# Decays kept in PSUM, scan inputs all on GpSimd, and attention scores computed once per query and once per key from stacked parts, in a two-layer decoder

## The edit

The decays go to two PSUM banks, one buffer in place of two, with the reset of the state written as a zero decay at the first token of a sequence (1024 elements a step, no gap). GpSimd makes the inputs of every step, from rows of B that go through HBM and are spread over the partitions by DMA. For the attention, Q and K are split into a rounded high part and the rest, written to HBM, and read back stacked: a head's 16 numbers in two parts fill 64 partitions, so that one product gives the full precision and the two heads of a pair have 128 partitions. The scores are computed twice: with the queries on the partitions, only for their maxima, and with the keys on the partitions, where the maxima are added by products with selected rows; the exponentials of these need no transpose. The maxima of four pairs are turned together. The keys are no longer masked, and the load of the weights WKV waits for the last score of the stage.

```diff
+        decays = ctx.enter_context(nc.psum_tensor("decays", [P, 1024], F32))
+        bank += [decays[:, 0:512], decays[:, 512:1024]]
...
+        PX = PRT[:, 0:2 * 3 * S].rearrange("p (a n) -> p a n", a=2)
+        MX = sb("MX", [P, 2, 2 * GP])
+        MXR = sb("MXR", [P, 2, 3, 32])
+        MR = sb("MR", [P, 2, 2 * P], BF16)
+        LESS = sb("LESS", [96, 96], BF16)
...
-        DBU = scan_mem[:, 0:2 * KD * SEG].rearrange("p (g l) -> p g l", l=SEG)
-        ST = scan_mem[:, 2 * KD * SEG:4 * KD * SEG].rearrange("p (g l) -> p g l", l=SEG)
+        DBU = scan_mem[:, 0:2 * KD * 2 * S].rearrange("p (a n) -> p a n", a=2)
+        scratch = DA[:].rearrange("p a g l -> p (a g l)")
+        ST = scratch[:, 0:KD * 2 * S].rearrange("p (g l) -> p g l", l=S)
+        QSR = [w[:].rearrange("p (a u j q) -> p a u j q", a=2, u=2, j=2)[:, a] for w in (
+            QST0, over("QST1", "QK", [P, 2 * GP * S], F32R)) for a in range(2)]
+        KSR = [w[:].rearrange("p (a u n) -> p a u n", a=2, u=2)[:, a] for w in (
+            over("KST0", "sqj", [P, GP * S], F32R), over("KST1", "DA", [P, GP * S], F32R, KD * 2 * S)) for a in range(2)]
...
+        DAP = decays[:].rearrange("p (g l) -> p g l", l=S)
...
+            def split_out(c, n, tile, part):
+                sp.dma_start(parts[n].rearrange("(k p) w t -> w p k t", k=KD)[part, :, :, c * 512:c * 512 + 512],
+                             tile[:, :, c * 512:c * 512 + 512]).then_inc(ev("parts%d" % c), 16)
...
+            def b_row(i):
+                if i >= 2:
+                    sp.wait_ge(ev("dbu"), 2 * (i - 1))
+                sp.dma_start(BROW[:, i % 2, :], rows_b[i:i + 1, :].broadcast_to([P, TOK])
+                             ).then_inc(ev("brow%d" % (i % 2)), 16)
+            def stacks(v):
+                if v >= 4:
+                    sp.wait_ge(ev("st_mm"), 4 * (v - 3))
+                b, us = v // 4, slice(2 * (v % 4), 2 * (v % 4) + 2)
+                q, k = (parts[n].rearrange("(u j d) w t -> j (d w) u t", j=2, d=HD)[:, :, us, b * S:(b + 1) * S]
+                        for n in range(2))
+                for j in range(2):
+                    for rep in range(2):
+                        row = 64 * j + 32 * rep
+                        sp.dma_start(QSR[v % 4][row:row + 32, :, j, :].bitcast(F32), q[j]
+                                     ).then_inc(ev("stack%d" % (v % 2)), 16)
+                        for w in range(2):
+                            sp.dma_start(KSR[v % 4][row + w:row + 32:2, :, :].bitcast(F32), k[j, rep::2]
+                                         ).then_inc(ev("stack%d" % (v % 2)), 16)
...
+            for c in range(2):
+                sp.wait_ge(ev("hi"), 4 * c + 2)
+                split_out(c, 0, QHI.bitcast(F32), 0)
+                sp.wait_ge(ev("lo"), 4 * c + 2)
+                split_out(c, 0, QT, 1)
+                sp.wait_ge(ev("hi"), 4 * c + 4)
+                split_out(c, 1, KHI.bitcast(F32), 0)
+                sp.wait_ge(ev("lo"), 4 * c + 4)
+                split_out(c, 1, KT, 1)
+                sp.wait_ge(ev("parts%d" % c), 16 * 4)
+                sp.wait_ge(ev("zero"), c + 1)
+                if c == 1:
+                    sp.wait_ge(ev("dt_sum"), KD)
+                stacks(2 * c)
+                stacks(2 * c + 1)
+            for s in range(0, 2 * NS, 2):
+                if s // 2 + 2 < NS:
+                    b_row(s // 2 + 2)
+                if s // 2 + 4 < NPAIR // 2:
+                    stacks(s // 2 + 4)
+            sp.wait_ge(ev("st_mm"), 2 * NPAIR)
...
+            def low_parts(c, hi, raw, dst, n):
                 cs = slice(c * 512, c * 512 + 512)
                 for k in range(KD):
...
+                    pool.wait_ge(ev("hi"), 4 * c + n + k + 1)
+                    pool.tensor_tensor(dst[:, k, cs], raw[:, k, cs], hi[:, k, cs].bitcast(F32), ALU.subtract
+                                       ).then_inc(ev("lo"), 1)
...
+            for c in range(2):
+                low_parts(c, QHI, QT, QLO, 0)
+                low_parts(c, KHI, KT, KLO, 2)
+            def scan_inputs(m):
+                i, half = m // 2, m % 2
+                if half == 0:
+                    pool.wait_ge(ev("brow%d" % (i % 2)), 16 * (i // 2 + 1))
+                if m >= 2:
+                    pool.wait_ge(ev("scan"), CREDIT + m - 1)
+                cs = slice(half * 512, half * 512 + 512)
                 pool.tensor_tensor(
-                    DBP[:, :, 1:].rearrange("p (k b) l -> p k b l", k=KD),
-                    DTU[:, :, 512:].rearrange("p k (b l) -> p k b l", b=2),
-                    BROW.rearrange("p (b l) -> p b l", b=2).unsqueeze(1).broadcast_to([P, KD, 2, S]), ALU.mult
-                ).then_inc(ev("dbu_p"), 1)
+                    DBU[:, half].rearrange("p (k n) -> p k n", k=KD), DTU[:, :, cs],
+                    BROW[:, i % 2, cs].unsqueeze(1).broadcast_to([P, KD, 512]), ALU.mult
...
-            for i in range(NS):
-                if i + 1 < NS:
-                    key_rows(2 * i + 3)
-                sum_states(2 * i)
-                if i + 1 < NS:
-                    scan_inputs(i + 1)
-                sum_states(2 * i + 1)
+            pool.wait_ge(ev("parts1"), 16 * 4)
+            own(pool.memset(QSR[2][64:, :, 0, :].bitcast(F32), 0.0))
+            own(pool.memset(QSR[3][64:, :, 0, :].bitcast(F32), 0.0))
+            own(pool.memset(QSR[2][0:64, :, 1, :].bitcast(F32), 0.0))
+            pool.memset(QSR[3][0:64, :, 1, :].bitcast(F32), 0.0).then_inc(ev("zero"), 1)
+            for m in range(2 * NS):
+                sum_states(m)
+                if m + 2 < 2 * NS:
+                    scan_inputs(m + 2)
...
+            def high_parts(c):
+                cs = slice(c * 512, c * 512 + 512)
+                for n, dst, raw in ((0, QHI, QT), (2, KHI, KT)):
+                    for k in range(KD):
+                        act.wait_ge(ev("qk_raw"), 4 * c + n + k + 1)
+                        act.activation(dst[:, k, cs], raw[:, k, cs], ACT.Copy).then_inc(ev("hi"), 1)
...
             def decay(m):
-                half = m % 2
-                act.wait_ge(ev("scan"), CREDIT + m - 1)
-                act.wait_ge(ev("dt_ready"), 3)
+                half, i = m % 2, m // 2
+                act.wait_ge(ev("scan"), CREDIT + m)
                 for k in range(KD):
-                    ins = act.activation(DA[:, half, 2 * k:2 * k + 2, 1:],
-                                         DT[:, k, half * 512:half * 512 + 512].rearrange("p (b l) -> p b l", b=2),
-                                         ACT.Exp, scale=A2[:, k, m // 2:m // 2 + 1])
+                    ins = act.activation(DAP[:, 2 * k:2 * k + 2, 1:],
+                                         DT[:, k, half * 512:half * 512 + 512].rearrange("p (b l) -> p b l", b=2)[:, :, 1:],
...
+            def max_parts(g, j):
+                if j == 0:
+                    act.wait_ge(ev("mx"), GP * (g + 1))
+                    act.activation(MXR[:, :, :, 0:2 * GP], MX[:].unsqueeze(2).broadcast_to([P, 2, 3, 2 * GP]), ACT.Copy
+                                   ).then_inc(ev("mr"), 1)
+                act.wait_ge(ev("t_mm"), 3 * g + j + 1)
+                act.activation(MR[0:96, g % 2, :], bank[0][0:96, 0:2 * P], ACT.Copy).then_inc(ev("mr"), 1)
+            def exponentials(s):
+                act.wait_ge(ev("st_mm"), 2 * s + 1)
+                if s >= 2:
+                    act.wait_ge(ev("o_mm"), s - 1)
+                act.activation(PX[:, s % 2, 0:2 * S], bank[KT0_BANK][:], ACT.Exp).then_inc(ev("exp0"), 1)
+                act.wait_ge(ev("st_mm"), 2 * s + 2)
...
+            decay(0)
+            for j in range(3):
+                max_parts(0, j)
+            act.wait_ge(ev("parts1"), 16 * 4)
+            for s in range(NPAIR):
+                turnover = s % GP == GP - 1 and s // GP + 1 < NGRP
+                if turnover:
+                    max_parts(s // GP + 1, 0)
+                exponentials(s)
+                if turnover:
+                    max_parts(s // GP + 1, 1)
+                if s + 1 < 2 * NS:
+                    decay(s + 1)
+                if turnover:
+                    max_parts(s // GP + 1, 2)
...
+            def queries_keys(i):
                 dve.wait_ge(ev("qk_mm0"), i + 1)
-                cs = slice(i // 2 * 512, i // 2 * 512 + 512)
-                dve.scalar_tensor_tensor(QT[:, i % 2, cs], bank[i][:], cq[:, 0:1], SBC[:, cs], ALU.mult, ALU.mult
-                                         ).then_inc(ev("q_raw"), 1)
+                c, w, k = i // 4, i // 2 % 2, i % 2
+                cs = slice(c * 512, c * 512 + 512)
...
-            for i in range(4):
-                queries(i)
+            dve.wait_ge(ev("dt_relu"), 4)
+            dve.memset(DAP[:, :, 0:1], 0.0)
+            for i in range(8):
+                queries_keys(i)
...
+            def maxima(n):
+                u = n % GP
+                dve.wait_ge(ev("s_mm"), 2 * n + 1)
```

(178 more changed lines are left out.)

228 lines of the change are left out of this document (66 added, 162 removed).

## The program it belongs to

```python
q = _bitlinear(x, w_q).reshape(B, S, H, D).transpose(0, 2, 1, 3)
k = _bitlinear(x, w_k).reshape(B, S, H, D).transpose(0, 2, 1, 3)
v = _bitlinear(x, w_v).reshape(B, S, H, D).transpose(0, 2, 1, 3)
attn = jnp.einsum('bhsd,bhtd->bhst', q, k) / np.sqrt(D).astype(np.float32)
causal = jnp.tril(jnp.ones((S, S), dtype=bool))
attn = jnp.where(causal[None, None], attn, NEG_INF)
attn = jax.nn.softmax(attn, axis=-1)
out = jnp.einsum('bhst,bhtd->bhsd', attn, v)
...
def step(state, inp):
    d, b, c, u = inp
    dA = jnp.exp(d[..., None] * A)
    state = state * dA + (d * u)[..., None] * b[:, None, :]
    y = jnp.einsum('bdn,bn->bd', state, c)
    return (state, y)
```

## Where the time went without the edit

| what | value |
| --- | --- |
| time, median of 3 runs | 488.13 us (486.76 to 496.15) |
| span of the profiled execution, slowest core | 487.7 us |
| spans of the 8 cores in it | 481.2 to 487.7 us |
| busy VectorE, TensorE, ScalarE, GpSimd | 384.3, 388.3, 261.5, 222.4 us |
| first scan starts, last scan starts | 63.3 us, 270.3 us |
| VectorE busy from 120 to 240 us | 119.83 of 120 us |
| GpSimd, ScalarE busy from 120 to 240 us | 83.82, 71.07 us |
| TensorE busy from 120 to 240 us, granted clock | 93.46 us, 0.74 to 0.87 |
| DMA from 65 to 255 us | 0 to 2 GB/s |

### Profiler output for the unedited kernel

The page is one execution under the profiler, slowest core; times in us unless marked ns, Lnnn a source line. Parts: engine busy times, 40 slices in busy tenths (PEclk is TensorE's granted clock), DMA queues, the critical chain, the costliest instruction groups (busy, mean ns, idle before and its releaser), DMA issues.

```text
span 487.7 us, 6271 instructions; the slowest of 8 cores (481.2 to 487.7 us)
## 1 busy us (share of the span) xinstructions
PE 388.3 (80%) x2107; PEld 292.7 (60%) x2107; DVE 384.3 (79%) x626; ACT 261.5 (54%) x577; POOL 222.4 (46%) x157
## 2 busy tenths in 40 slices
PE   5998577778987777677777619688868999899997
PEld 2443366666876666565666405457645978786675
DVE  2789779999999999999999997889997232553422
ACT  2749576554666555656555113879943532572321
POOL 8256987767766666776675570005810000000000
PEclk9889969777777878889988567889999878899999
DMA  8600000000000000000002200220077824000000
GB/s 231 220 1 1 0 0 1 1 0 1 1 2 0 0 2 0 1 0 2 0 1 64 111 0 0 88 87 0 0 233 210 270 66 172 1 1 1 0 1 11
DMA packets 4178, 21.75 MB, mean 45 GB/s; under 512 B 681, under 2 KB 1714, under 8 KB 2866
## 3 DMA queue, kind: packets, MB, share of 16 engines
q1 hardware_dynamic: 4146, 21.35, 13.6%
HBM read 21.22 MB, written 0.13 MB: 44 GB/s over the span
## 4 chain that ended last, share of the span: by engine, by line
DVE 50%; PE 31%; issue 7%; ACT 5%; POOL 4%; DMA 2%; SPq 0%; DVEq 0%; ACTq 0%; POOLq 0%
PE bank L1220 27%; DVE scan_mem L947 25%; DVE PROD L956 7%; DVE mx L929 4%; DVE XN L840 2%; DMA CTXP<-ctxT_dram 2%; POOL QK L387 1%; POOL QTO L380 1%; DVE stats L814 1%; ACT UD L673 1%; DVE rm L1062 1%; ACT PROD L642 1%; POOL QK L381 1%; PE bank L1564 1%; DVE XN L1037 1%
## 5 line engine op out<-in xcount | busy, mean ns | idle before, releaser
L404 POOL TENSOR_TENSOR Y<-Y,PROD 128x1024 f32<-128x1024 f32 x32 | 75.5, 2360 | 30.5 <-DVE PROD L956 30.5
L553 ACT ACTIVATE PR<-bank,mx 128x256 f32<-128x256 f32 (+1 forms) x128 | 46.9, 420 | 60.3 <-DVE mx L929 60.3
L947 DVE TENSOR_TENSOR_SCAN scan_mem<-DA,QTC 128x1028 f32<-128x1028 f32 x16 | 68.4, 4276 | 0.1
L1220 PE MATMUL bank<-BC,SEL 128*128 128x512 bf16 x64 | 28.6, 449 | 40.9 <-DVE PROD L956 37.6
L1220 PEld LDWEIGHTS bank<-ATTN,PT 128*128 128x128 f32 x384 | 55.4, 216 | 7.5 <-issue 7.2
L947 DVE TENSOR_TENSOR_SCAN scan_mem<-DA,scan_mem 128x1028 f32<-128x1028 f32 x16 | 59.5, 3719 | 0.0
L1220 PE MATMUL bank<-ATTN,PT 128*128 128x17 f32 x384 | 54.0, 268 | 6.2 <-DVE XN L966 6.2
L393 POOL TENSOR_TENSOR QTC<-DTU,QTC 128x1024 f32<-128x1024 f32 x16 | 37.8, 2363 | 34.6 <-DVE scan_mem L947 34.5
L1220 PE MATMUL bank<-sqj,QK 128*128 128x256 f32 (+1 forms) x128 | 40.0, 401 | 7.6 <-ACT PR L553 7.4
L562 ACT ACTIVATE PT<-bank 128x256 f32<-128x256 f32 x64 | 31.4, 491 | 27.1 <-PE bank L1355 26.8
L572 ACT ACTIVATE DA<-UD,A 128x512 f32<-128x512 f32 x64 | 42.8, 726 | 4.4 <-POOL DTU L423 4.4
(11 more groups left out here) (304 smaller groups left out, 858.3 us busy)
## 6 DMA issues: line engine op xcount, KB each, us to landing
WEA<-we_dram SPq DMA_DIRECT2D x4, 768.0 KB, 9.4
QK<-wkv_dram SPq DMA_DIRECT2D x1, 2048.0 KB, 7.6
WQ<-wq_dram SPq DMA_DIRECT2D x1, 2048.0 KB, 8.2
UD<-wo_dram SPq DMA_DIRECT2D x1, 2048.0 KB, 8.4
X<-x_dram SPq DMA_DIRECT2D x1, 1024.0 KB, 7.2
QK<-w_dram SPq DMA_DIRECT2D x1, 1024.0 KB, 11.0
CF<-cf_dram SPq DMA_DIRECT2D x1, 1024.0 KB, 12.0
CP<-cp_dram SPq DMA_DIRECT2D x1, 1024.0 KB, 15.0
```

Of the source, the lines that this page charges most:

```text
L404: pool.tensor_tensor(ys, ys, PROD[:, m % 2].rearrange("p (k b) l -> p k (b l)", k=KD), ALU.add).then_inc(ev("y_acc"), 1)
L553: ins = act.activation(PR[:, u % 2, j, 0:nk * P], sbank[:, j * S:j * S + nk * P], ACT.Exp, bias=mx[:, u % 4, j:j + 1])
L947: dve.tensor_tensor_scan(ST.rearrange("p g l -> p (g l)"), DA[:, m % 2].rearrange("p g l -> p (g l)"), (DBU, DBP)[m % 2].rearrange("p g l ...
L1220: return pe.matmul(o, l, r, start=start, stop=stop)
```

## Timing with the edit

Run time went down by 1.0%.

The changed kernel takes 483.16 us (median of 5 runs, 482.95 to 487.83), the kernel before on the same chip 488.13 us (486.76 to 496.15). The ratio is 0.990, with a 95% interval from 0.9874 to 0.9926: five microseconds less, beyond the uncertainty, within 2%. The forecast was 482 us. The total is right; most of the terms it was added up from are not. In some executions the cores of one die had a lower granted clock than those of the other and the time was longer; a ratio with an interval leaves these out, a median holds every execution, and of the five executions with the maxima turned in one part only one, of 483.5 us, would be left.

What follows compares the result with a forecast made beforehand. VectorE's list of work was taken to bound the stage where scan and attention run side by side. The sum was 488 - 19 - 4 + 10 + 7 = 482 us, range 463 to 504 us.

Steps and rivals of the forecast that it cites:

- the turn of the maxima: Shared stage: turning the maxima every four pairs runs through three engines in a circle; 1 us for each of seven, 7 us.
- VectorE set the loop before: Stage where scan and attention run side by side: VectorE has no idle time, so its list, 6.93 us a step, sets the length.
- GpSimd with two operations of 2.36 us a step: Shared stage: GpSimd's 4.72 us a step fits under VectorE's 6.3 us, so it does not become the limit.
- I count 4 us: Scan: decays in PSUM may relieve it of a read from SBUF; 4 us counted of a possible 10 us.
- The same elements to scan, to multiply and to reduce: 19 us less: VectorE's scan steps: the input product goes, the other work stays; 32 x 0.60 = 19 us less.
- the strongest way to a slower time: TensorE: scores computed twice, held behind each read-out, add 0.8 us to 32 steps, giving 508 us; slower by over 2%: 0.26.
- My estimate is 10 us: Ahead of the first scan: five maxima first, Q and K parts written to HBM and read back, partly hidden; 10 us added.

## Looking back

### Why the scan became fast: GpSimd and VectorE exclude each other

The scans before were not evenly slow. Their timeline with GpSimd's:

```profile
63.33 3.05 DVE L947 TENSOR_TENSOR_SCAN scan_mem<-DA,scan_mem 128x1028 f32<-128x1028 f32 x1
...
76.04 2.37 POOL L404 TENSOR_TENSOR Y<-Y,PROD 128x1024 f32<-128x1024 f32 x1
76.67 3.89 DVE L947 TENSOR_TENSOR_SCAN scan_mem<-DA,scan_mem 128x1028 f32<-128x1028 f32 x1
78.37 2.47 POOL L413 TENSOR_SCALAR sqj<-QK,own 128x256 f32<-128x256 f32 x1
82.36 2.36 POOL L404 TENSOR_TENSOR Y<-Y,PROD 128x1024 f32<-128x1024 f32 x1 [1.51 <-DVE PROD L956]
82.53 4.34 DVE L947 TENSOR_TENSOR_SCAN scan_mem<-DA,QTC 128x1028 f32<-128x1028 f32 x1
```

What counts for a scan is the operation that GpSimd has already begun when the scan starts. The scan at 82.53 us overlaps such an addition for 2.19 us, the one at 76.67 us for 1.74 us, the one at 63.33 us an input product for 0.89 us. Taken off, 2.15, 2.15 and 2.16 us are left, and the same sum gives 2.15 to 2.16 us for all 32 scans, on each of the 8 cores. So a scan whose two sources both lie in SBUF did nothing while such an operation ran on GpSimd. It goes the other way too: the key mask at 78.37 us takes 2.47 us on record and ends at 80.84 us, just after the scan (80.56 us), while one that met no scan took 0.48 us.

The Trainium skill, "SBUF — State Buffer", section "SBUF: two separate sides", says that VectorE with two SBUF inputs and a GpSimd operation that reads SBUF contend for a port pair, which is an exclusive lock: whichever "starts first gets the pair for the whole instruction; the other fully blocks". The trace agrees, with 2.15 to 2.16 us left after every overlap, and so do the first two experiments below.

### Experiments

The first four kernels ran on one chip beside the kernel before, which took 504.0 us there; the last two on another, where it took 502.6 us. What is slower for the changed kernel there is mainly the part behind the loop (on the second of these chips 228.8 us from the last scan on in place of 213.9, and from 320 us on a granted clock of 0.80 in place of 0.96); its loop is the same, 5.77 us a step. Times are therefore compared inside a group, and steps (of the slowest core, if nothing is said) with each other.

**The additions left out, in the kernel before.**

```diff
-                pool.tensor_tensor(ys, ys, PROD[:, m % 2].rearrange("p (k b) l -> p k (b l)", k=KD), ALU.add
-                                   ).then_inc(ev("y_acc"), 1)
+                pool.memset(cpool[:], 0.0).then_inc(ev("y_acc"), 1)
...
```

> The kernel before with GpSimd's 32 additions of the products left out (each is a 2-element memset; the output then lacks the scan's states). Theory A, a scan with both sources in SBUF stands still while GpSimd runs an operation with two SBUF sources: all 32 scans come down from 3.05 to 4.46 us to 2.15 us plus what still overlaps with GpSimd's input products, so the mean is under 2.4 us, and the kernel takes 425 to 450 us, where TensorE, busy 10.4 us of each pair of steps, begins to limit. Theory B, the scan's time is its own (its operands' places or values): the scans stay at 3.9 and 4.3 us and the time at 485 to 488 us.

Measured, one run: 451.0 us against 504.0. VectorE's groups from 70 to 220 us:

```profile
L955 DVE TENSOR_TENSOR PROD<-scan_mem,bank 128x1024 f32<-128x1024 f32 x29 | 35.0, 1208 | 0.0
L946 DVE TENSOR_TENSOR_SCAN scan_mem<-DA,scan_mem 128x1028 f32<-128x1028 f32 x15 | 34.3, 2287 | 0.0
L946 DVE TENSOR_TENSOR_SCAN scan_mem<-DA,QTC 128x1028 f32<-128x1028 f32 x15 | 34.3, 2286 | 0.0
```

Theory A holds: with decays still in SBUF a scan takes 2.29 us once GpSimd is out of the way, and the key masks take 0.48 us each where they had 2.33 us. A step is 5.11 us. Two things in it were off: VectorE, busy 129.2 of 130 us, still sets the pace and not TensorE, and 451.0 us lies just above the 425 to 450 us expected, on a chip where the kernel before is slower as well. The time lies at 0.895 of the kernel before.

**Decays in SBUF, in the changed kernel.**

```diff
-        DAP = decays[:].rearrange("p (g l) -> p g l", l=S)
+        DAP = SBC.rearrange("p (g l) -> p g l", l=S)
...
-                dve.tensor_tensor_scan(ST.rearrange("p g l -> p (g l)"), decays[:], DBU[:, m % 2], 0.0,
+                dve.tensor_tensor_scan(ST.rearrange("p g l -> p (g l)"), SBC, DBU[:, m % 2], 0.0,
```

> The changed kernel with its decays in SBUF in place of two PSUM banks (one buffer, no gaps, everything else as changed). Theory A, the scan stands still while GpSimd runs: GpSimd works 4.71 us on end behind each read-out, the scan starts 1.1 us into it, so it takes 2.15 + 3.6 = 5.75 us, a step 1.22 + 1.10 + 5.75 = 8.1 us in place of 5.77, and the kernel about 555 us (535 to 570). Theory B, a second read from SBUF costs a fixed amount: a scan takes 4.05 us as the mean before, a step 6.4 us, the kernel 500 to 505 us. Theory C, the place of the decays doesn't matter and TensorE hides it: 483 us.

Measured: 531.9 us, ratio to the kernel before 1.054 (1.039 to 1.068); a step is 6.68 us. The timeline:

```profile
183.05 2.37 POOL L507 TENSOR_TENSOR Y<-Y,PROD 128x1024 f32<-128x1024 f32 x1
183.13 4.43 DVE L1015 TENSOR_TENSOR_SCAN DA<-ATTN,scan_mem 128x1024 f32<-128x1024 f32 x1
185.36 4.36 POOL L497 TENSOR_TENSOR scan_mem<-DTU,QTC 128x1024 f32<-128x1024 f32 x1
```

The scan waits for the addition, until 185.42 us, and then runs 2.14 us to 187.56; the input product, issued meanwhile, waits for the scan and takes 4.36 us. The mechanism is that of theory A, but its size was wrong (531.9 us is under the 535 to 570 us expected), as I let only VectorE wait: a scan pays for one operation of GpSimd and not for both (3.87 us in the mean, not 5.75), and GpSimd pays for the rest (its input product 4.14 us in the mean, not 2.36). Theory B's 4.05 us are near the mean by chance: the scans lie between 2.28 and 4.43 us. So, everything else as changed, the move to PSUM takes a step from 6.68 to 5.77 us, and the changed kernel without it is slower than the kernel before.

**The product with V in bf16, in the changed kernel.**

```diff
-        V = ATTN[:, 0:2176].rearrange("p (t h d) -> p t h d", t=T, h=H)
+        V = ATTN[:, 0:1088].bitcast(BF16).rearrange("p (t h d) -> p t h d", t=T, h=H)
...
-        PX = PRT[:, 0:2 * 3 * S].rearrange("p (a n) -> p a n", a=2)
+        PX = PRT[:, 0:3 * S].bitcast(BF16).rearrange("p (a n) -> p a n", a=2)
```

> The changed kernel with the exponentials and V in bf16 for the product with V (a coarser result of the attention): 192 products in one pass each where there were 384 records, 2.5 us of TensorE's work a step by the mean of 316 ns, now under 1.2 us. Theory A, TensorE's work sets the steps of the loop: a step falls from 5.77 to 4.8 to 5.1 us, until GpSimd's 4.71 us limits, and the kernel takes 455 us (448 to 465). Theory B, GpSimd, VectorE or the turn of the maxima through three engines sets the steps: 478 to 483 us.

Measured: 481.7 us, ratio to the kernel before 0.952 (0.938 to 0.966); the changed kernel stands at about 0.99. The row of the product in it:

```profile
L1276 PE MATMUL bank<-ATTN,PRT 128*128 128x17 bf16 x192 | 10.5, 177 | 1.3 <-ACT PRT L664 1.3
```

10.5 us where 384 passes had 66.1 us. A step falls to 5.06 us, as theory A said; TensorE is busy 82.9 of 120 us, at a granted clock of 0.74 in place of 0.67, so that fewer passes and more clock act together here. The 455 us expected with it were missed: 0.7 us less in each of 31 steps is 22 us, on a chip where the other parts take longer, and the 481.7 us alone would fit the range of theory B. It is the step that decides between the two. Ordinary steps are now 4.44 us, VectorE's own list, but every fourth is still up to 8.09 us. So TensorE's work, at the clock it was granted, set the ordinary steps, and the turn of the maxima is a cost of its own.

**The second half's parts written behind the first stack, in the changed kernel.**

```diff
...
+            parts_out(0)
+            sp.wait_ge(ev("parts0"), 16 * 4)
+            sp.wait_ge(ev("zero"), 1)
+            stacks(0)
+            parts_out(1)
+            stacks(1)
+            sp.wait_ge(ev("parts1"), 16 * 4)
+            sp.wait_ge(ev("zero"), 2)
+            sp.wait_ge(ev("dt_sum"), KD)
+            stacks(2)
+            sp.wait_ge(ev("s_mm"), 5)
+            stacks(3)
...
```

> The changed kernel with another order in the DMA issuing queue alone: the second half of Q and K is written to HBM behind the first stack of loads and not behind the second. Theory A, the queue's time of 0.6 us for each of a stack's 12 DMAs is on the path to the first scan, because the writes wait behind 24 of them: the first scan starts at 82 to 85 us in place of 89.5, and the kernel is 4 to 7 us faster than the changed one, 476 to 479 us. Theory B, moving the data or TensorE and ScalarE set the start: the first scan at 88 to 90 us, 483 us.

Measured: 496.8 us (494.1 to 499.0), ratio to the kernel before 0.984 (0.970 to 0.998). The first scan starts at 84.1 us, the median of 8 cores, against 89.0 us in the changed kernel, in both of its profiles; the step stays at 5.77 us. On its slowest core the first of the second half's writes is issued at 57.1 us in place of 68.8, and the first scan stands at

```profile
83.44 2.28 DVE L1021 TENSOR_TENSOR_SCAN DA<-decays,scan_mem 128x1024 f32<-128x1024 f32 x1
```

So the order in the queue is worth 5 us of the start, as theory A said. In time it isn't resolved: the interval holds 0.99. The three stacks ahead of the first scan, 3 x 7.4 = 22 us of issuing, stay; a start with fewer DMAs was not tried.

**The changed kernel again**, as the yardstick of the second group.

> The changed kernel as it is, as the yardstick of this group of runs: its first scan at 89.5 us and a step of 5.77 us as in its first profile, and 0.99 of the time of the kernel before on the same chip.

Measured: 498.3 us (496.2 to 501.1) against 502.6 (502.3 to 504.7), first scan at 90.1 us and 5.77 us a step, as in the first profile; the quotient of the medians is 0.991.

**The maxima turned in one part, in the changed kernel.**

```diff
-                    act.activation(MXR[:, :, :, 0:2 * GP], MX[:].unsqueeze(2).broadcast_to([P, 2, 3, 2 * GP]), ACT.Copy
-                                   ).then_inc(ev("mr"), 1)
-                act.wait_ge(ev("t_mm"), 3 * g + j + 1)
+                    act.activation(MXR[:, :, 0, 0:2 * GP], MX[:], ACT.Copy).then_inc(ev("mr"), 1)
+                act.wait_ge(ev("t_mm"), g + 1)
...
-                if turnover:
-                    max_rows(s // GP + 1, 1)
...
-                if turnover:
-                    max_rows(s // GP + 1, 2)
...
```

> The changed kernel with the maxima of four pairs turned as one bf16 part in place of three (8 of 12 products with the identity, both subtractions and two of three copies to SBUF fall away; the rounded maxima shift a query's exponentials and their sum alike). Theory A, the passage of the maxima from ScalarE to TensorE and back three times, in both engines' fixed order, makes every fourth step long: the seven long steps fall from 7.86 us to 5.5 to 6.5 us, and the kernel is 10 to 16 us faster than the changed one of this group. Theory B, the long steps come from the single wait for the maxima of all four pairs, which stays: they stay above 7.3 us, and the kernel is less than 4 us faster.

Measured: 486.0 us (483.5 to 493.2) against 498.3 (496.2 to 501.1) for the changed kernel, 12.3 us less; no run of the one is as long as the shortest of the other. The six long steps fall from 7.86 to 6.68 us in the mean, a little over what was expected. Two of the steps behind a turn grow in exchange, from 5.07 to 6.70 us. All steps together have a mean of 5.44 us, which makes the loop 10 us shorter. Theory A holds in the main: the passages of the maxima between the two engines cost, but a part of the long step stays with one passage.

### Why the prediction was right, and where it was not

The forecast of 482 us met 483.2 us, and that was luck: the loop gained 28.1 us where 16 were forecast (19 for the removed product and 4 for PSUM, less 7 for the turns of the maxima), the start lost 26.2 us where 10 were, and the two misses cancelled.

That VectorE set the loop before, and that GpSimd with two operations of 2.36 us a step would not set it after: right. VectorE was busy 119.8 of 120 us before, and GpSimd is busy 94.1 of 120 us after.

"I count 4 us" for the decays in PSUM: this is the step that failed, by far. The scan fell from 4.00 to 2.28 us in the mean, 55 us over 32 steps. It wasn't a somewhat quicker read but the end of an exclusion. While GpSimd ran an operation on SBUF, a scan with two SBUF sources stood still; every one of the 32 scans before is 2.15 us plus what was left of the GpSimd operation under way when it started. With GpSimd's additions left out and the decays still in SBUF, scans took 2.29 us; with the decays moved back to SBUF alone, the changed kernel took 531.9 us on a chip where the kernel before took 504.0, and a step of its loop 6.68 us in place of 5.77. The varying durations, 3.05 to 4.46 us for one shape, stood in the trace of before.

"The same elements to scan, to multiply and to reduce: 19 us less": the removed product was priced rightly by its record, 0.60 us a step, but the list of 6.33 us left after it was 4.61 us in truth, because of the scan.

TensorE, named only as the strongest way to a slower time with 0.8 us more a step from scores computed twice, did become the limit, but not for that reason: its busy time for a step went from 5.20 to 5.36 us only, as the transposes of the exponentials fell away. It was VectorE's list that sank beneath it. VectorE's list could run at 4.44 us a step, the loop runs at 5.77, so the waits return 41 of the 69 us that (6.68 - 4.44) x 31 gives. With the product with V in bf16, which takes about 1.7 us of TensorE's records out of a step (the granted clock rose from 0.67 to 0.74 with it), the ordinary steps fell to 4.44 us and the kernel took 0.952 of the time of the kernel before. The turn of the maxima (for every four pairs they pass three times between ScalarE and TensorE) was put at 1 us a time, 7 us; six steps with it are 7.86 us long against 5.27 us for the others, 2.6 x 6 = 16 us, and with the maxima turned in one part in place of three the kernel took 486.0 us in place of 498.3 on the same chip.

"My estimate is 10 us" for what lies ahead of the first scan: it was 26.2 us. The estimate went by how long data takes to move (7.6 us for 2 MB), and left out how long many DMAs take to issue in one queue. A stack of Q and K for two pairs is 12 DMAs at 0.6 us. The second half's parts were complete at 60.2 us, but their writes stood behind two stacks until 68.8 us; of the 20.6 us from there to the first scan, 10.4 went into issuing the writes and the third stack, 5.9 into waiting for them to land, and 4.3 into clearing tiles, scores and maxima. Writing the second half behind the first stack brought the first scan from 89.0 to 84.1 us. How much of the rest fewer DMAs would save stays open.

The main cause of the measured outcome: moving the decays to PSUM freed VectorE from GpSimd (a scan of 2.28 us in place of 4.00); the loop then ran into TensorE's list, hardly longer in busy time than before (5.36 us a step against 5.20), and into the turn of the maxima, and kept 28.1 us of the gain; and the detour of Q and K through HBM took 26.2 us back ahead of the first scan.

### What to carry to other kernels

Where an instruction of one shape shows several durations, subtract its overlap with the other engine's operation already under way before pricing anything; here a spread of 3.05 to 4.46 us became 2.15 us each time, and a source moved to PSUM took 55 us off VectorE's list, the removed product 19. Before pricing a transfer by its bytes, count its DMAs and multiply by the time of issue in their queue. And when the limiting engine is relieved, compare its new list (4.44 us) with the next engine's busy time per step at the clock it is granted (5.36 us): here the new step, 5.77 us, followed that and not the relief.

### What the hardware showed that I had not expected

The exclusion between VectorE and GpSimd works instruction by instruction in both directions: a key mask of 0.48 us took 2.47 us behind a scan, an input product of 2.36 us took 4.36.

TensorE was granted less clock while it was busier: 0.67 with 111.4 of 120 us busy, against 0.74 to 0.87 with 93.5 of 120. It went between 1.2 and 2.4 GHz inside the loop; from 183 to 188 us it was 2.4 GHz with 4.90 us busy, from 189 to 194 us 1.2 GHz with 4.97 us busy. The Trainium skill, "TensorE: Matmul & The Clock Gate", section "What's actually happening", says that activity releases the throttle. The two stretches don't fit busy time on record as its measure, as the busier one had the lower clock. What in the mix of passes does was not tried.

The same changed kernel took 483.2 us on one chip and 498.3 us on another with the same step of 5.77 us; 14.9 us of the difference lie behind the start of the last scan, and from 320 us on the granted clock was 0.96 on the one and 0.80 on the other. Why the chips differ stays open.
